# A quantized feed-forward block on eight cores: new order of ScalarE's work, of the half exchanges, of the residual additions and of the closing layer norm

## The diff under test

Five edits. In the last group ScalarE does the next unit's absolute values ahead of the squares of the unit before, and the squares move to one unit later; VectorE adds three of a unit's four sums at its end and the fourth one in the next unit. In a down product the half exchanges are issued within the product instead of behind its quarters. The residual copies use two buffers of 4 KB a partition, each added by one DMA (before: four of 2 KB, of which the first four copies of a group use only two). In the closing layer norm the sums of the next token tile come between the statistics and the results of this one, and results are computed and sent in halves. Eight of the transposes that save the normed input come ahead of the first product, in four banks, instead of among its matmuls in one.

```diff
 def part_buffer(e):
-    return e % 2 if e % (2 * NC) < 4 else e % 4
+    return (e // 2) % 2
...
-        part = [YB[:, 0:HT], YB[:, HT:2 * HT], IABS[:].bitcast(F32), IRUN[:].bitcast(F32)]
-        ypart = lambda e: part[part_buffer(e)]
+        part = [YB[:], IM[:, 0:2 * T].bitcast(F32)]
+        ypair = lambda e: part[part_buffer(e)]
+        ypart = lambda e: ypair(e)[:, (e % 2) * HT:(e % 2 + 1) * HT]
...                                                          # SyncE
-                    h.dma_start(out=yout[k], in_=yres[k]).then_inc(d_out, 16)
+                    h.dma_start(out=yout[k][:, i * T:(i + 1) * T], in_=yres[k][:, i * T:(i + 1) * T]).then_inc(d_out, 16)
...                                                          # TensorE
                 perm_x(1)
+                for n in range(NC, NC + 8):
+                    turn(n)
...
-                    turn(NC + c)
+                    if c < 8:
+                        turn(NC + 8 + c)
...
                                 for c in range(NC):
                                     mm = h.matmul(dst, src[:, c * T + k * 128:c * T + (k + 1) * 128], w3[:, :, c, :],
                                                   start=(c == 0), stop=(c == NC - 1))
+                                    if b == 2 and after_group and (q, c) == (0, 4):
+                                        perm_inter(UNITS[v - 1][1], 0)
+                                    if b == 2 and after_group and (q, c) == (1, 8):
+                                        perm_inter(UNITS[v - 1][1], 1)
+                                if b == 3 and q == 0 and v + 2 < NU:
+                                    perm_weights(v + 2)
                             mm.then_inc(dn_mm, 1)
-                            if b == 2 and after_group:
-                                perm_inter(UNITS[v - 1][1], 0)
-                            if b == 3:
-                                if after_group:
-                                    perm_inter(UNITS[v - 1][1], 1)
-                                if v + 2 < NU:
-                                    perm_weights(v + 2)
...                                                          # ScalarE
+                    last = dn_index(w) is not None and dn_index(w) >= LAST
                     if gu_index(w) is not None:
                         silu(gu_index(w), 1)
-                    elif dn_index(w) is not None and w < NU - 1:
-                        for e in range(dn_index(w) + 2, dn_index(w) + 4):
-                            (down_copy if e < LAST else y_square)(e)
+                    elif dn_index(w) is not None and not last:
+                        down_copy(dn_index(w) + 2)
                     if v + 1 < NU:
                         weight_abs(v + 1, 0)
                     if gu_index(w) is not None:
                         inter_abs(gu_index(w))
+                    elif dn_index(w) is not None and not last:
+                        down_copy(dn_index(w) + 3)
                     if v + 1 < NU:
                         weight_abs(v + 1, 1)
                     if gu_index(u) is not None:
                         silu(gu_index(u), 0)
-                    elif dn_index(u) is not None and u < NU - 1:
-                        e = dn_index(u)
-                        (down_copy if e < LAST else y_square)(e)
+                    elif dn_index(u) is not None and dn_index(u) < LAST:
+                        down_copy(dn_index(u))
+                    if last and w < NU - 1:
+                        y_square(dn_index(w))
+                        y_square(dn_index(w) + 1)
                     if v + 1 < NU:
                         weight_sticky(v + 1, 0)
-                    if dn_index(u) is not None and u < NU - 1:
-                        e = dn_index(u) + 1
-                        (down_copy if e < LAST else y_square)(e)
+                    if dn_index(u) is not None and dn_index(u) < LAST:
+                        down_copy(dn_index(u) + 1)
+                    if last and w < NU - 1:
+                        y_square(dn_index(w) + 2)
                     if v + 1 < NU:
                         weight_sticky(v + 1, 1)
+                    if last and w < NU - 1:
+                        y_square(dn_index(w) + 3)
+                y_square(DN_ALL - 4)
                 for b in range(4):
-                    y_square(DN_ALL - 4 + b)
                     h.wait_ge(y_rec, b + 1)
                     h.activation(fstd[b], fvar[b], Act.Sqrt).then_inc(y_std, 1)
+                    if b < 3:
+                        y_square(DN_ALL - 3 + b)
...                                                          # VectorE, loop over v
-                    elif dn_index(w) is not None and w < NU - 1:
-                        for e in range(dn_index(w) + 2, dn_index(w) + 4):
-                            if e >= LAST:
-                                y_add(e)
...
                             weight_div(v, 0)
+                        if dn_index(w) is not None and dn_index(w) >= LAST and w < NU - 1:
+                            y_add(dn_index(w) + 3)
...
-                    elif dn_index(u) is not None and u < NU - 1:
-                        for e in range(dn_index(u), dn_index(u) + 2):
-                            if e >= LAST:
-                                y_add(e)
+                    elif dn_index(u) is not None and LAST <= dn_index(u) and u < NU - 1:
+                        for e in range(dn_index(u), dn_index(u) + 3):
+                            y_add(e)
+                y_add(DN_ALL - 4)
                 for b in range(4):
-                    y_add(DN_ALL - 4 + b)
                     y_statistics(b)
...
+                    if b < 3:
+                        y_add(DN_ALL - 3 + b)
+                    y_result(b)
...                                                          # GpSimd
-                for e in range(LAST):
+                for e in range(0, LAST, 2):
...
-                    h.dma_start(out=resd[j][:, 2 * (e % 4):2 * (e % 4) + 2].rearrange("p k i m -> p (k i m)"), in_=ypart(e),
-                                accum_op=Alu.add).then_inc(d_acc[part_buffer(e)], 16)
+                    h.dma_start(out=resd[j][:, 4 * b:4 * b + 4].rearrange("p k i m -> p (k i m)"), in_=ypair(e),
+                                accum_op=Alu.add).then_inc(d_acc[b], 16)
```

More of the change, by code:

```diff
@@ L84, in part_buffer @@
 def part_buffer(e):
-    return e % 2 if e % (2 * NC) < 4 else e % 4
+    return (e // 2) % 2
 def part_uses(e, b):
-    return sum(1 for k in range(e) if part_buffer(k) == b)
+    return sum(1 for k in range(0, e - e % 2, 2) if part_buffer(k) == b)
 def slots_to_quantize(u):
@@ L153, in build_program @@
         rbank = (bank[3], bank[4], bank[5], bank[7])
-        turn_bank = lambda n: (bank[0], bank[3], bank[4], bank[5])[n % 4] if n < NC else psI
+        turn_bank = lambda n: (bank[0], bank[3], bank[4], bank[5])[n % 4] if n < NC + 8 else psI
         islot = lambda t: INTER[:, t * T:(t + 1) * T]
@@ L228, in build_program @@
         d_w = [[sem(f"d_w{s}{i}") for i in range(2)] for s in range(2)]
-        d_acc = [sem(f"d_acc{i}") for i in range(4)]
+        d_acc = [sem(f"d_acc{i}") for i in range(2)]
         d_rl = [sem(f"d_rl{j}") for j in range(NC // 2)]
@@ L349, in _ @@
                         h.wait_ge(iq_y, (NG - 1) * NC + 2 * j + 2)
-                        for k in range(e, e + 4):
+                        for k in (e, e + 2):
                             h.wait_ge(d_acc[part_buffer(k)], 16 * (part_uses(k, part_buffer(k)) + 1))
                         h.dma_start(out=yt[:, j], in_=resd[j].rearrange("p k i m -> p k (i m)")).then_inc(d_rl[j], 16)
-                for k in range(8):
+                for n in range(16):
+                    k, i = n // 2, n % 2
                     if k % 2 == 0:
-                        h.wait_ge(y_nrm_s, k // 2 + 1)
+                        h.wait_ge(y_nrm_s, k + i + 1)
                     else:
-                        h.wait_ge(y_nrm_v, k // 2 + 1)
-                    h.dma_start(out=yout[k], in_=yres[k]).then_inc(d_out, 16)
-                h.wait_ge(d_out, 16 * 8)
+                        h.wait_ge(y_nrm_v, k + i)
+                    h.dma_start(out=yout[k][:, i * T:(i + 1) * T], in_=yres[k][:, i * T:(i + 1) * T]).then_inc(d_out, 16)
+                h.wait_ge(d_out, 16 * 16)
             @blk.tensor
@@ L387, in turn @@
                     h.wait_ge(ln_nrm, n + 1)
-                    if n >= NC:
+                    if n >= NC + 8:
                         h.wait_ge(t_cp, n)
@@ L507, in _ @@
                 perm_x(1)
+                for n in range(NC, NC + 8):
+                    turn(n)
                 h.wait_ge(ln_var, 2)
-                h.wait_ge(t_cp, NC)
+                h.wait_ge(t_cp, NC + 8)
                 h.wait_ge(w_q, 2)
@@ L605, in inter_abs @@
                         if g >= 2:
-                            h.wait_ge(d_acc[3], 16 * part_uses((g - 1) * 2 * NC, 3))
```

(71 more changed lines are left out.)

## What the kernel has to compute

```python
def _q_act(x): return _quantize_mx(x, 2, 3.0, 2.0, 7.5)   # blocks of 32 along the last axis share one exponent
def _q_w(w):   return _quantize_mx(w, 2, 1.0, 2.0, 6.0)
def _mx_linear(x, w): return jnp.einsum('bsh,oh->bso', _q_act(x), _q_w(w))

x = hidden                                     # (4, 2048, 2048); I = 8192, D = 128
x = _layernorm(x + attention(x, w_q, w_k, w_v, w_o, gate, M, z))
inter = silu(_mx_linear(x, w_gate)) * _mx_linear(x, w_up)
x = _layernorm(x + _mx_linear(inter, w_down))
```

## Where the time went without the edit

| | |
|---|---|
| time, median of 3 runs | 1885.07 us (1883.73 to 1904.72) |
| the profiled execution | 1899.25 us; span of its slowest core 1897.7 us |
| spans of the 8 cores | 1864.7 to 1897.7 us |
| PE (TensorE) busy | 1583.8 us, 83% |
| DVE (VectorE) busy | 1612.8 us, 85% |
| ACT (ScalarE) busy | 1136.2 us, 60% |
| chain that ended last | PE 38%, issue 22%, DVE 21%, ACT 10%, DMA 7% |
| accumulating DMA queue | 13824 packets, 25.17 MB, 9.9% of 16 engines' span |

### One profiled run, no edit

One profiled execution on the slowest core, in us unless ns is written; L12 is line 12 of the kernel. 1 busy time (PEld: TensorE's weight loads), 2 busy tenths in 40 slices (PEclk: granted clock), 3 DMA queues, 4 the chain that ended last, 5 costly groups with the idle time before them and its releaser, 6 DMA issues.

```text
span 1897.7 us, 26825 instructions; the slowest of 8 cores (1864.7 to 1897.7 us)
## 1 busy us (share of the span) xinstructions
PE 1583.8 (83%) x9004; PEld 923.1 (49%) x9004; DVE 1612.8 (85%) x2005; ACT 1136.2 (60%) x984; POOL 92.2 (5%) x100
## 2 busy tenths in 40 slices
PE   2679768999989888789898888888888987888675
PEld 1453333444434334578433435775343335777564
DVE  2847897999999999867999998787999998997774
ACT  4714736777566666566666665575666665655454
POOL 0000000000000000122000000221000001120000
PEclk7767789999989999899999999999999998999888
DMA  9910343344423333699533334897333335997214
GB/s 288 299 42 7 88 113 105 133 152 151 142 100 124 133 133 133 142 174 210 151 127 131 133 133 144 161 191 172 133 133 134 133 134 121 222 235 211 100 46 178
DMA packets 67431, 274.76 MB, mean 145 GB/s; under 512 B 6624, under 2 KB 23776, under 8 KB 40160
## 3 DMA queue, kind: packets, MB, share of 16 engines
q1 hardware_dynamic: 53472, 247.88, 40.9%
q0 software_dynamic: 13824, 25.17, 9.9%
HBM read 231.08 MB, written 41.94 MB: 144 GB/s over the span
## 4 chain that ended last, share of the span: by engine, by line
PE 38%; issue 22%; DVE 21%; ACT 10%; DMA 7%; DVEq 1%; SPq 1%; ACTq 0%
PE bank L541 12%; PE bank L543 12%; PE bank L566 8%; ACT ABS L583 6%; DVE WQ L857 5%; DMA WST<-wdA 4%; DVE Y L849 3%; DMA WST<-wuA 2%; DVE Y L838 2%; DVE ABS L801 2%; DVE ABS L796 1%; DMA INTER<-xprev 1%; ACT IM L614 1%; DVE INTER L931 1%; PE bank L497 1%
## 5 line engine op out<-in xcount | busy, mean ns | idle before, releaser
L541 PE MATMUL bank<-XQ,WQ 128*128 128x512 bf16 x1984 | 764.2, 385 | 94.7 <-DVE WQ L857 94.7
L543 PE MATMUL bank<-XQ,WQ 128*128 128x512 bf16 x1984 | 764.2, 385 | 0.0
L586 ACT ACTIVATE WST<-WST 128x2048 bf16<-128x2048 uint16 x192 | 469.7, 2494 | 0.0
L838 DVE SCALAR_TENSOR_TENSOR Y<-WST,WINV 128x2048 f16<-128x2048 f32 x192 | 438.9, 2289 | 3.8 <-ACT WST L586 2.4
L583 ACT ACTIVATE ABS<-WST 128x2048 bf16<-128x2048 bf16 x192 | 363.7, 1901 | 78.7 <-DMA WST<-wdA 48.4
L566 PE MATMUL bank<-WQ,IQ 128*128 128x256 bf16 x3072 | 357.0, 280 | 47.0 <-DVE WQ L857 44.3
L541 PEld LDWEIGHTS bank<-XQ,WQ 128*128 128x128 bf16 x1984 | 196.5, 99 | 350.4 <-issue 129.4
L566 PEld LDWEIGHTS bank<-WQ,IQ 128*128 128x128 bf16 x3072 | 307.6, 101 | 95.8 <-issue 51.9
L543 PEld LDWEIGHTS bank<-XQ,WQ 128*128 128x128 bf16 x1984 | 196.5, 99 | 234.7 <-issue 13.7
L594 ACT ACTIVATE INTER<-bank 128x512 f32<-128x512 f32 x128 | 76.3, 597 | 310.6 <-PE bank L543 296.4
L857 DVE TENSOR_TENSOR WQ<-Y,WEM 128x4096 bf16<-128x4096 f16 x96 | 220.1, 2292 | 22.6 <-DVE Y L849 22.6
(11 more groups left out here) (144 smaller groups left out, 1135.2 us busy)
## 6 DMA issues: line engine op xcount, KB each, us to landing
WST<-wgA SPq DMA_DIRECT2D x64, 1024.0 KB, 5.4
WST<-wuA SPq DMA_DIRECT2D x64, 1024.0 KB, 5.3
WST<-wdA SPq DMA_DIRECT2D x64, 1024.0 KB, 7.3
resd<-YB POOLq DMA_DIRECT2D x54, 256.0 KB, 9.6
resd<-IM POOLq DMA_DIRECT2D x42, 256.0 KB, 11.1
INTER<-xprev SPq DMA_DIRECT2D x16, 512.0 KB, 14.3
INTER<-xown SPq DMA_DIRECT2D x16, 512.0 KB, 14.5
resd<-IQ SPq DMA_DIRECT2D x32, 256.0 KB, 3.4
```

What stands on the lines that cost most here:

```text
L541: h.matmul(psG(n, hf)[:], wq[:, c * 128:(c + 1) * 128], xs, start=(c == 0), stop=(c == NC - 1))
L543: mm = h.matmul(psU(n, hf)[:], wq[:, 2048 + c * 128:2048 + (c + 1) * 128], xs, start=(c == 0), stop=(c == NC - 1))
L586: h.activation(lobf(wtile(v, i)), lo16(wtile(v, i)), Act.Copy, scale=STICKY).then_inc(w_stk, 1)
L838: h.scalar_tensor_tensor(Y16[:, i * 2048:(i + 1) * 2048].rearrange("p (c m) -> p c m", m=128), wtile(v, i).rearrange("p (c m) -> p c m", m ...
```

## Timing with the edit

Faster: a run takes 3.3% less time than it did.

The changed kernel takes 1831.19 us (median of 4 runs, 1826.22 to 1870.39) against 1888.99 us for the kernel before in the same rounds: a ratio of 0.9672, 95% interval [0.9594, 0.9750]. Medians are of all runs; the ratios leave out disturbed executions.

The account below looks back on a forecast made before the run. The prediction took a loop through three engines to bound the last group, and exchange and buffer waits the down stages' starts. Its terms, 27 + 13 + 3 = 43 us from 1885, gave 1842 us, between 1822 and 1866.

Parts of the forecast that it names:

- The first term: Last group: absolute values first removes most of VectorE's 6.01 us wait, 4.5 to 5 us for each of 6 units, 27 us.
- The floor: Last group: with absolute values first, the product's 16 to 16.7 us become the limit, VectorE having about 15.8 us a unit.
- The second term: Three places where a down product follows a gate-up group: earlier exchanges, no shared buffers, 4 to 5 us each, 13 in all.
- The shared buffers: Same three places: ScalarE's 17.3 us of waits for the accumulating DMA in two buffers go, part of the 13 us.
- The strongest way to the other side: Earlier down units: pair additions land too late for two buffers, 6 us in each of 24, near 1985 us; slower 0.04.
- The third term: At the end: halves let the first results go about 1 us earlier and shorten the last; stream stays, 3 us.
- The transposes: Transposes that save the normed input, moved ahead of the first product: counted as nothing.

## Review

### Why the prediction was right, and the step that was off

The kernel went from 1888.99 to 1831.19 us, ratio 0.9672 [0.9594, 0.9750]; forecast were 1842 us from 1885, with a range of 1822 to 1866, as 27 us less in the last group, 13 in the down stages before it and 3 at the end. The direction and the places were right. All three terms were off, the reason of the first was incomplete, and half of the reason of the second was wrong.

**The main cause is the order of ScalarE's and VectorE's lists in the last group.** With that alone the kernel took 0.9809 [0.9755, 0.9862] of the time before, and the last group 90.9 us instead of 123.5, as in the whole change: 32.6 of the 62.6 us by which the traces' median spans differ.

**The first term, 27 us for the last group, was too small, and its reason was incomplete.** The prediction read VectorE's 6.01 us wait as ScalarE doing the next unit's absolute values only after all squares of the unit before. That order is in the code, but it is not what costs most. Moving only the absolute values ahead of the two squares just before them gave 1.6 us a unit (21.7 to 20.1) and no measurable gain in all, 0.9961 [0.9917, 1.0005]. Moving only the squares one unit later, absolute values still behind them, gave 4.6 us a unit (to 17.1). So the loop was closed mainly by squares that waited for sums which VectorE makes only at the end of a unit's work: ScalarE stood idle 10.16 us at such a square, with the sticky bits and then the absolute values behind it, although neither needed the sum. The whole order, both moves with VectorE's sums regrouped, gave 6.3 us a unit, to 15.4.

**The floor was mis-sized, and two slips partly cancelled.** The sum stopped at the product's 16 to 16.7 us, taken from matmul times of the kernel before. From 21.8 us that leaves 5.1 to 5.8 us a unit; the prediction wrote 4.5 to 5, and took them 6 times. Five units gained 6.3 us and a sixth 1.1: the gain of a unit was put too low, their number too high, so that 27 came as near to 32.6 as it did is in part luck. The matmuls behind the floor had run at a mixed clock: the granted clock was 0.88 and 0.92 in two units there, between TensorE's levels of 1.2 and 2.4 GHz, with a pause of some 3.6 us ahead of every product. With the pauses down to 1.2 us the clock in the last group was 1.00 and a unit's matmuls took 14.24 us. The Trainium skill, "TensorE: Matmul & The Clock Gate", Part 1, says that the clock is throttled by default and that activity releases it; the trace agrees, 1.00 with short pauses and about 0.9 with long ones. The new limit is VectorE, busy 58.42 of 61 us there, and the spacing went down by 6.3 us, a little over VectorE's whole wait of 6.0.

The windows of the changed kernel show both, over four units; PEclk is third from the end of a row:

```profile
core 0: us, PE busy (x) PEld busy (x) DVE busy (x) ACT busy (x) POOL busy (x), PEclk, DMA share, GB/s
1713.00:1728.00 15.00, 14.24 (x129) 12.54 (x129) 14.44 (x28) 11.30 (x21) 0.00 (x0) 1.00 0.42 141
1728.00:1744.00 16.00, 14.24 (x129) 12.55 (x129) 15.44 (x32) 11.90 (x21) 0.00 (x0) 1.00 0.38 132
...
sum 61.00, PE 56.88 PEld 50.19 DVE 58.42 ACT 44.09 POOL 0.00; mean PE 14.22 PEld 12.55 DVE 14.61 ACT 11.02 POOL 0.00
```

**The second term, 13 us for the exchanges and the shared buffers together, measured 26.3.** It counted 4 to 5 us at each of the three places where a down stage begins, and nothing for the rest of a stage. The traces, cut by steps, tell the parts apart (a step goes from the end of one unit's weights on VectorE to the next; us, three stages together, medians of the 8 cores; kernels that an edit does not touch there agree within 0.6 us in the first column and 6.5 in the second):

| kernel | first three steps of a stage | other six steps |
|---|---|---|
| before | 168.4 | 296.8 |
| exchanges alone | 154.9 | 295.3 |
| buffers of 4 KB alone | 168.5 | 280.9 |
| changed, fourth copies put back | 156.3 | 283.1 |
| changed | 151.5 | 287.5 |

The exchanges work where a stage begins: 13.5 us, 4.5 a place, which is the price that the prediction gave. VectorE's wait for the intermediate's exchange fell by 14.4 us (22.3 to 7.9), so it was worth about its full length.

The shared buffers, the other half of the reason, were worth nothing where they were waited for. With the 4 KB buffers alone ScalarE's wait for the accumulating DMA in the first three steps fell from 16.8 to 0.3 us (medians of the cores), and these steps took as long as before. What the 4 KB buffers gave, 15.9 us, lies in the other steps, for which the prediction counted nothing: 0.9895 [0.9864, 0.9927] of the whole time. There ScalarE's wait for the weights' loads fell from 50.0 to 27.1 us and VectorE's wait for the absolute values behind them from 35.5 to 21.0, while the wait for the accumulating DMA rose from 6.0 to 13.4. So with the buffers alone the gain goes with loads that are waited for less. Why they are, by larger packets, by half as many DMAs or by another moment of the copies, was not tried. In the whole change ScalarE still waits 41.5 us for loads in these steps, so how much of this reason carries over there stays open too.

A third edit there, ScalarE's fourth copy of a unit moved between the absolute values, shows no gain in all: with it put back the stages took 438.6 us against 439.7. The 4.8 us that it gives in the first steps (151.5 against 156.3) do not show in the whole.

**The strongest way to the other side came only in part.** It had the pair additions land too late for two buffers, some 6 us of waiting in each of 24 units. In the changed kernel ScalarE does wait longer for the accumulating DMA, 37.6 us against 22.0 before (medians of the cores), but that is 1.6 us a unit, and the stages got shorter all the same. Additions of 512 KB take a median 11.0 and 9.4 us to land, those of 256 KB took 9.6 and 11.1: twice the bytes in about the same time.

**The third term, 3 us for halving the output DMAs at the end, was nothing.** The results still take 24.9 us from the first one leaving to the end of the span, 24.5 before. The prediction was right that the stream stays, and wrong that halves shorten it. The last result was computed 11.0 us after the first one left, where it was 15.0, but the 16 DMA engines were busy without a gap in the middle of the stream, a share of 1.03 from 1807 to 1817 us and of 1.01 before, from 1880 to 1890: what is ready sooner only waits longer there.

**The transposes, counted as nothing, may be worth some 3 to 5 us:** up to the fourth unit's weights the kernels with the new order of transposes took 299.4 and 300.5 us, the six others 302.8 to 305.6. That was not run alone.

### What to carry to other kernels

When an engine that works through one list waits, ask what stands behind the instruction at which it idles, not only what it waits for: moving the consumer of a late result one round later freed 4.6 us a unit, moving the work that looked late ahead of what stood just before it freed 1.6. A wait is worth its length only where the step around it gets shorter: 14.4 us less of one wait gave about as much, 16.5 us less of another gave nothing. And a floor taken from a matmul time is only one if the granted clock in that stretch was full; read it from a stretch where it was, or the sum stops too early.

### What was not expected of the hardware

A DMA of 512 KB that is added into DRAM lands nearly as soon as one of 256 KB did: medians of 9.2 to 11.2 us over cores and buffers in the changed kernel, 7.7 to 11.1 before. The packets themselves got only somewhat cheaper: with 25.17 MB in 6912 packets instead of 13824, the accumulating queue took 9.0% of 16 engines' 1824.6 us instead of 9.9% of 1897.7, that is 380 ns a packet against 217, so twice the bytes for 1.75 times the time. Most of a packet's time goes by the byte; a fixed part of 54 ns would fit these two figures, which is an estimate from them. The Trainium skill, "DMA: Bandwidth & Descriptors", "Why small descriptors are slow (HBM only)", gives a fixed overhead of each packet; the trace agrees in direction.
